# Groups of four batches: four down products in the four column tiles at once, without a total product, and the sum written in the slot of its first term

## The chip, the core and the metric

One core of a Trainium2 chip runs the kernel. The metric is the time of one execution on the device, in microseconds (us), lower is better. The kernel before takes 406.24 us, the median of three runs (406.03 to 406.3). Its inputs start in the chip's memory and its output ends there; nothing is timed on the host.

## What is computed

```python
# x (64, 128, 2048) f32;  weights (16, 128, 128);  A (8, 2048, 16);  B (8, 16, 2048), all f32
# condition: one of 16 per batch;  adapter: one of 3..7 per batch
y = x + einsum('bct,bcd->bdt', x, weights[condition])        # per batch: y = (W + 1)^T x
z = y + einsum('bnr,bor->bno', einsum('bni,bri->bnr', y, B[adapter]), A[adapter])
```

For each of the 64 batches this is a full 128 x 128 product over 2048 columns (y), a narrow product that brings 2048 columns down to rank 16 (v), and one that brings v up to 2048 columns again, added to y. Per batch 1 MiB of x is read and 1 MiB of z is written.

## The kernel before

**The work of one batch.** The columns are 16 chunks of 128. `mix` (line 297) makes y transposed, with a chunk of x as the weights and W + 1 as the moving operand, all in f32: 4 chunks fill one of three banks `y_ps`, and there are 4 such steps (g = 0 to 3). Each f32 product is two rows of the trace, so a step is 8 rows. ScalarE keeps each bank in `y_sb` (line 422). `down` (line 310) multiplies 16 chunks of y by `b_sel`, 16 columns wide: chunk c goes to column tile c mod 4 of the array, so each of the four tiles adds up a quarter of the sum in 16 rows of `part_cols`. VectorE copies this (line 495) and `total` (line 318), one f32 product with the matrix `spread`, adds the quarters and repeats the result 8 times over the 128 rows. VectorE splits that into three bf16 terms (`split_v`, lines 500 to 508). `up` (line 322) is 16 bf16 products of chunk c of `a_sel` and `v_terms` into the four banks `up_ps`. VectorE adds `y_sb` and `up_ps` into a z slot (`finish`, line 521). `a_sel` is a copy (line 516) of the wanted adapter from `a_stack`, which is built once at the start: `split_a` splits the adapters into three terms (lines 480 to 491) and `turn` (line 351) transposes them through PSUM.

**The order of the work.** Every engine has a list written out by hand. TensorE's for batch b (`step`, line 356) is: mix step 0 of b, down of b-1, up of b-2, mix step 1, total of b-1, mix steps 2 and 3. VectorE's is finish of b, split of b+1, pick of b+2's adapter, copy of part of b+2. GpSimd picks the weights W (line 229, it adds the identity) and B (line 235). SyncE issues all transfers on one queue: in its loop the load of x for batch b+6 once batch b+2 has been mixed (line 172), then the store of z of b once it is done (line 186). There are 4 slots of x, 4 of y and 4 of z; the z slots lie in the memory of `a_terms`, which is free after the start. The last two batches are made, finished and stored bank by bank (lines 333 and 579).

**Waits that the change touches.** A mix step waits until ScalarE has kept the bank that it writes. `keep` waits for z of the batch that held this y slot. `up` waits for its terms, its adapter, and until the sum of the batch before it is done (`z_done`), since there is only one `up_ps`. `finish` waits until the earlier store out of its z slot has landed.

Of the kernel before, what the change touches and what calls it, by code (L numbers as in the profile page):

```python
# [32 lines left out]
F32 = mybir.dt.float32  # L33
BF16 = mybir.dt.bfloat16
I32 = mybir.dt.int32

V_TERM = [1, 1, 1, 2, 2, 2, 3, 3]
A_TERM = [1, 2, 3, 1, 2, 3, 1, 2]


def cond_mix_adapter_kernel(nc, x, condition, adapter, mix_w, up_a, down_b, out):

# [8 lines left out]
    GROUPS = CHUNKS // 4  # L51
    BANK = 512
    EARLY = T - 4 * P
    SLOTS = 4
    BODIES = N // SLOTS
    LEAD = SLOTS + 2
# [4 lines left out]

    bank_of = [n % Y_BANKS for n in range(SLOTS * GROUPS)]
    bank_of[-1] = 1
# [8 lines left out]
    def banks_before(b):  # L72

        return WHOLE + (b - WHOLE) * GROUPS

    def wait(engine, sem, value):

        if not isinstance(value, int) or value > 0:
            engine.wait_ge(sem, value)

    with ExitStack() as ctx:
# [5 lines left out]

        x_sb = [sb(f"x_sb{s}", [C, T]) for s in range(SLOTS)]
        y_sb = [sb(f"y_sb{s}", [P, CHUNKS * D]) for s in range(SLOTS)]
# [3 lines left out]
        w_first = [sb(f"w_first{b}", [C, D]) for b in range(SLOTS)]  # L93
        b_all = sb("b_all", [P, ADAPTERS * CHUNKS * R])
        a_all = sb("a_all", [P, ADAPTERS * CHUNKS, R])
        a_rest = sb("a_rest", [P, ADAPTERS * CHUNKS, R])
        a_terms = sb("a_terms", [P, ADAPTERS * CHUNKS, TERMS, R], BF16)

        a_terms_flat = a_terms[:, :, :, :].rearrange("p m j r -> p (m j r)").bitcast(F32)
        z_sb = [a_terms_flat[:, s * T:(s + 1) * T] for s in range(SLOTS)]  # L100
# [6 lines left out]
        spread = sb("spread", [P, TERMS, R])  # L107
        minus_v1 = sb("minus_v1", [P, 1])
        minus_v2 = sb("minus_v2", [P, 1])
        part_sb = sb("part_sb", [P, D])  # L110
# [3 lines left out]
        v_terms = [sb(f"v_terms{s}", [P, D], BF16) for s in range(2)]  # L114
# [4 lines left out]

        part_cols, v_cols = v_ps[:, 0:D], v_ps[:, D:2 * D]  # L120
# [29 lines left out]
        a_ready_act = sem("a_ready_act")  # L150
# [459 lines left out]
```

## Time and profile before

| what | value |
|---|---|
| median of 3 runs | 406.24 us |
| span of the profiled execution | 404.4 us |
| lowest and highest run | 406.03, 406.3 us |
| TensorE busy | 386.0 us |
| VectorE, ScalarE, GpSimd busy | 300.0, 163.2, 63.3 us |
| granted clock of TensorE, mean | 0.996 |
| moved between memory and core | 137.77 MB, 341 GB/s over the span |
| transfer queues' packets | 94.3% of 16 engines' span |

The page gives no time of its own for the profiled execution beside its span; the median stands 1.84 us above the span, which is what lies around the first and last instruction. Busy times of TensorE are those of pipelined rows, whose ends overlap; distances between starts say what a row costs. A few records of matmuls can be missing.

### The profile page before, as it was taken

Reading aid. Unit: us, or ns where it says so; the run is one execution under the profiler, and the core shown is the slowest. Engines: PE = TensorE matmul, PEld = TensorE weight load, DVE = VectorE, ACT = ScalarE, POOL = GpSimd, SP = SyncE. Lnnn points to the kernel's source line nnn. Section 1 sums busy time; section 2 is a strip of 40 time slices with the busy share of each in tenths; the row PEclk is TensorE's granted clock in tenths of the full one; section 3 lists DMA queues with packets and bytes.
Section 4 is the critical chain, followed back from the end, with each engine's and each line's share of the span. In section 5 each row is a group of like instructions: output and inputs, shape, how many; then the busy total and the mean of one; then the engine's idle time right before and its main releaser. Section 6 shows DMA issues by size and latency. Waiting matters only on the chain.

```text
span 404.4 us, 14375 instructions
## 1 busy us (share of the span) xinstructions
PE 386.0 (95%) x5376; PEld 363.3 (90%) x5376; DVE 300.0 (74%) x478; ACT 163.2 (40%) x269; POOL 63.3 (16%) x150
## 2 busy tenths in 40 slices
PE   3899989999999999999999999999999999999992
PEld 3798889999999999999999999999999999999982
DVE  0977777787778777877786777778777877777785
ACT  1675333344334334433443343344334433443440
POOL 1711111111111111111111111111111111111100
PEclk9999999999999999999999999999999999999998
DMA  6984899999999999999999999999999999999837
GB/s 213 421 335 178 307 310 293 370 363 357 370 361 350 340 387 353 348 372 360 361 369 349 355 360 351 362 357 370 378 356 333 350 369 370 359 331 390 356 156 260
DMA packets 20607, 137.77 MB, mean 341 GB/s; under 512 B 2292, under 2 KB 2804, under 8 KB 4340
## 3 DMA queue, kind: packets, MB, share of 16 engines
q1 hardware_dynamic: 20596, 137.64, 94.3%
q8 instruction: 6, 0.10, 0.1%
q14 instruction: 5, 0.04, 0.0%
HBM read 70.52 MB, written 67.11 MB: 340 GB/s over the span
## 4 chain that ended last, share of the span: by engine, by line
PE 89%; DVE 3%; POOL 2%; DMA 2%; issue 1%; SPq 1%; ACT 0%; DVEq 0%; POOLq 0%
PE y_ps L297 55%; PE v_ps L310 15%; PE up_ps L322 15%; PE v_ps L318 4%; DMA w_first<-in_mix_w 1%; POOL spread L266 1%; DVE a_terms L521 1%; PE up_ps L351 1%; DVE a_terms L579 1%; ACT a_stack L433 0%; DVE a_sel L516 0%; DMA cond_sb<-in_condition 0%; SPq L176 0%; DVE v_rest L502 0%; POOLq L233 0%
## 5 line engine op out<-in xcount | busy, mean ns | idle before, releaser
L297 PE MATMUL y_ps<-w_sel,x_sb 128*128 128x128 f32 x2048 | 256.2, 279 | 6.4 <-POOL w_sel L241 6.3
L297 PEld LDWEIGHTS y_ps<-w_sel,x_sb 128*128 128x128 f32 x2048 | 241.6, 194 | 7.2 <-issue 7.0
L422 ACT COPY y_sb<-y_ps 128x512 f32<-128x512 f32 x256 | 150.3, 587 | 222.8 <-PE y_ps L297 222.7
L521 DVE TENSOR_TENSOR a_terms<-y_sb,up_ps 128x2048 f32<-128x2048 f32 x62 | 141.9, 2289 | 50.1 <-PE up_ps L322 50.1
L322 PEld LDWEIGHTS up_ps<-v_terms,a_sel 128*128 128x128 bf16 x1024 | 57.5, 98 | 16.3 <-issue 13.6
L322 PE MATMUL up_ps<-v_terms,a_sel 128*128 128x128 bf16 x1024 | 68.3, 220 | 3.2 <-DVE v_terms L508 2.3
L310 PE MATMUL v_ps<-y_sb,b_sel 128*16 128x128 f32 x2048 | 68.5, 274 | 1.4 <-issue 1.2
L229 POOL TENSOR_TENSOR w_sel<-w_all,ident 128x128 f32<-128x128 f32 x60 | 27.5, 458 | 208.1 <-PE y_ps L297 207.8
L310 PEld LDWEIGHTS v_ps<-y_sb,b_sel 128*16 128x16 f32 x2048 | 50.3, 96 | 9.4 <-issue 1.8
L516 DVE COPY a_sel<-a_stack 128x2048 bf16 x63 | 43.0, 683 | 0.6 <-ACT a_stack L433 0.6
L235 POOL COPY b_sel<-b_all 128x256 f32 x64 | 26.8, 419 | 102.1 <-PE v_ps L310 101.1
L495 DVE COPY part_sb<-v_ps 128x128 f32<-128x128 f32 x63 | 18.4, 291 | 29.6 <-PE v_ps L310 29.4
L508 DVE SCALAR_TENSOR_TENSOR v_terms<-v_second,minus_v,v_rest 128x128 bf16<-128x128 bf16 x64 | 27.2, 425 | 2.3
L318 PE MATMUL v_ps<-part_sb,spread 128*128 128x128 f32 x128 | 25.0, 277 | 0.5 <-ACT part_sb L472 0.4
L502 DVE SCALAR_TENSOR_TENSOR v_rest<-v_first,minus_v,v_ps 128x128 f32<-128x128 bf16 x64 | 22.2, 348 | 2.3
L318 PEld LDWEIGHTS v_ps<-part_sb,spread 128*128 128x128 f32 x128 | 19.4, 192 | 1.0 <-ACT part_sb L472 0.7
L505 DVE CAST v_second<-v_rest 128x128 bf16<-128x128 f32 x64 | 17.2, 269 | 2.2
L500 DVE CAST v_first<-v_ps 128x128 bf16<-128x128 f32 x64 | 18.2, 284 | 0.7 <-PE v_ps L318 0.6
L351 PE MATMUL up_ps<-ident_bf,a_terms 128*128 128x128 bf16 x128 | 7.8, 219 | 1.3 <-POOL spread L266 1.3
L351 PEld LDWEIGHTS up_ps<-ident_bf,a_terms 128*128 128x128 bf16 x128 | 7.4, 98 | 1.5 <-POOL spread L266 1.5
L433 ACT COPY a_stack<-up_ps 128x1024 bf16<-128x1024 bf16 x8 | 7.7, 1016 | 1.8 <-PE up_ps L351 1.8
L480 DVE CAST a_terms<-a_all 128x1024 bf16<-128x1024 f32 x2 | 1.5, 762 | 8.7 <-DMA a_all<-in_up_a 8.7
(29 smaller groups left out, 36.7 us busy)
## 6 DMA issues: line engine op xcount, KB each, us to landing
x_sb<-in_x SPq DMA_DIRECT2D x63, 1024.0 KB, 8.3
out_z<-a_terms SPq DMA_DIRECT2D x62, 1024.0 KB, 10.1
out_z<-a_terms SPq DMA_DIRECT2D x8, 256.0 KB, 3.0
a_all<-in_up_a SPq DMA_DIRECT2D x2, 512.0 KB, 7.0
b_all<-in_down_b SPq DMA_DIRECT2D x1, 1024.0 KB, 10.2
w_all<-in_mix_w SPq DMA_DIRECT2D x1, 1024.0 KB, 14.8
x_sb<-in_x SPq DMA_DIRECT2D x1, 768.0 KB, 4.2
w_first<-in_mix_w SPq DMA_DIRECT2D x4, 64.0 KB, 7.2
```

Source lines behind the costliest of these rows:

```text
L229: nc.gpsimd.tensor_tensor(w_sel[s][:, :], w_all[:, bass.ds(which * D, D)], ident[:, :], ALU.add).then_inc(w_ready, 1)
L235: nc.gpsimd.tensor_copy(b_sel[s][:, :], b_all[:, bass.ds(which * (CHUNKS * R), CHUNKS * R)]).then_inc(b_ready, 1)
L297: last = nc.tensor.matmul(y_ps[bank_of[n]][:, j * D:(j + 1) * D], x_sb[k][:, c * P:(c + 1) * P], w_sel[k % 2][:, :], start=True, stop=True)
L310: last = nc.tensor.matmul(part_cols[Q * t:Q * t + R, :], b_sel[k % 2][:, c * R:(c + 1) * R], y_sb[k][:, c * D:(c + 1) * D], start=(q == 0) ...
L318: nc.tensor.matmul(v_cols, spread[:, :, :].rearrange("p j r -> p (j r)"), part_sb[:, :], start=True, stop=True).then_inc(v_made, 1)
L322: return nc.tensor.matmul(up_ps[:, c * D:(c + 1) * D], a_sel[k % 2][:, c * P:(c + 1) * P], v_terms[k % 2][:, :], start=True, stop=True)
L351: last = nc.tensor.transpose(stack_ps[a % 2][:, c * P:(c + 1) * P], a_terms[:, a * CHUNKS + c, :, :].rearrange("p j r -> p (j r)"), ident_ ...
L422: nc.scalar.copy(y_sb[k][:, g * BANK:(g + 1) * BANK], y_ps[bank_of[k * GROUPS + g]][:, :]).then_inc(y_kept, 1)
L502: nc.vector.scalar_tensor_tensor(out=v_rest[:, :], in0=v_first[:, :], scalar=minus_v1[:, 0:1], in1=v_cols, op0=ALU.mult, op1=ALU.add).then ...
L508: nc.vector.scalar_tensor_tensor(out=v_terms[s][:, :], in0=v_second[:, :], scalar=minus_v2[:, 0:1], in1=v_rest[:, :], op0=ALU.mult, op1=AL ...
L516: nc.vector.tensor_copy(a_sel[s][:, :], a_flat[:, bass.ds(which * T, T)]).then_inc(a_ready, 1)
L521: nc.vector.tensor_tensor(z_sb[k], y_sb[k][:, :], up_ps[:, :], ALU.add).then_inc(z_done, 1)
```

## The change

Batches go in 16 groups of four. TensorE mixes group i and beside it does the down products of group i-1, all four batches at once, batch t in column tile t: for each chunk four products follow each other, one per batch and tile, and each tile adds up all 16 chunks of its own batch. `b_sel` now holds each chunk's 16 columns twice, so a tile's weights are 32 columns wide and v comes out in both halves of its 32 rows. `total`, `spread`, `part_sb` and its copy are gone. VectorE splits the four v at once, in 5 instructions per group (4 per batch before). ScalarE then puts the terms together: four copies of 32 rows per batch (`place`), 16 per group. The four up products of group i-1 stand between mix steps of group i. z is written where y was, so there are 8 slots of y and none of z; `keep` now waits until the store out of its slot has landed, which `finish` did before. SyncE's order per group is load, load, store, load, store, load, store, store. A load is still issued once the batch four before it, which held its slot, has been mixed. The load of `b_all` comes after those of batches 2 and 3. At the start the down and up products of batches 0 to 3 no longer stand among the transposes; at the end the down product of the last four batches and all four of their up products come after the last mix step.

```diff
-    bank_of = [n % Y_BANKS for n in range(SLOTS * GROUPS)]
-    bank_of[-1] = 1
+    bank_of = [n % Y_BANKS for n in range(Y_SLOTS * BANKS)]      # X_SLOTS 4, Y_SLOTS 8, NG 16, BANKS 4
...
-        b_sel = [sb(f"b_sel{s}", [P, CHUNKS * R]) for s in range(2)]
+        b_sel = [sb(f"b_sel{t}", [P, CHUNKS, 2, R]) for t in range(GROUP)]
...
@@ sync
+            def turn(i, half):
+                ahead, behind, s = GROUP * (i + 1), GROUP * (i - 1), GROUP * half
+                load(ahead, 0)
+                load(ahead + 1, 1)
+                store(behind, s)
+                load(ahead + 2, 2)
+                store(behind + 1, s + 1)
+                load(ahead + 3, 3)
+                store(behind + 2, s + 2)
+                store(behind + 3, s + 3)
...
@@ gpsimd
-            with pool.Fori(1, BODIES) as i:
-                for k in range(SLOTS):
-                    select_w(i * SLOTS + k, k % 2)
-                    select_b(i * SLOTS + k, k % 2)
+            with pool.Fori(1, NG) as i:
+                b = i * GROUP
+                select_w(b, 0)
+                select_w(b + 1, 1)
+                for k in range(GROUP):
+                    select_b(b + k, i, k)
+                select_w(b + 2, 0)
+                select_w(b + 3, 1)
...
@@ tensor
-            def total(b):
-                pe.wait_ge(part_kept, b + 1)
-                nc.tensor.matmul(v_cols, spread[:, :, :].rearrange("p j r -> p (j r)"), part_sb[:, :],
-                                 start=True, stop=True).then_inc(v_made, 1)
+            def down(i, half):
+                pe.wait_ge(y_kept, BANKS * GROUP * (i + 1))
+                pe.wait_ge(b_ready, GROUP * (i + 1))
+                for c in range(CHUNKS):
+                    for t in range(GROUP):
+                        last = nc.tensor.matmul(
+                            v_cols[Q * t:Q * t + Q, :], b_sel[t][:, c, :, :].rearrange("p o r -> p (o r)"),
+                            y_sb[GROUP * half + t][:, c * D:(c + 1) * D], start=(c == 0), stop=(c == CHUNKS - 1),
+                            tile_position=(0, Q * t))
+                last.then_inc(down_made, 1)
...
-                mix(b, k, 0, landed)
-                down(b - 1, (k - 1) % SLOTS)
-                up(b - 2, (k - 2) % SLOTS)
-                mix(b, k, 1)
-                total(b - 1)
-                mix(b, k, 2)
-                mix(b, k, 3)
+            def group(i, half):
+                b, behind, landed, s = i * GROUP, (i - 1) * GROUP, i * 16 + 16, GROUP * half
+                mix(b, s, 0, landed)
+                mix(b, s, 1)
+                down(i - 1, 1 - half)
+                mix(b, s, 2)
+                mix(b, s, 3)
+                mix(b + 1, s + 1, 0, landed)
+                mix(b + 1, s + 1, 1)
+                up(behind, 0)
+                mix(b + 1, s + 1, 2)
+                mix(b + 1, s + 1, 3)
+                mix(b + 2, s + 2, 0, landed)
+                up(behind + 1, 1)
+                mix(b + 2, s + 2, 1)
+                mix(b + 2, s + 2, 2)
+                mix(b + 2, s + 2, 3)
+                up(behind + 2, 2)
+                mix(b + 3, s + 3, 0, landed)
+                mix(b + 3, s + 3, 1)
+                mix(b + 3, s + 3, 2)
+                up(behind + 3, 3)
+                mix(b + 3, s + 3, 3)
...
             turn(0)
             turn(1)
-            down(0, 0)
             mix(2, 2, 0, 16)
             mix(2, 2, 1)
             turn(2)
             turn(3)
...
+            group(1, 1)
+            with pe.Fori(1, NG // 2) as p:
+                group(p * 2, 0)
+                group(p * 2 + 1, 1)
+            down(NG - 1, 1)
+            up(N - 4, 0)
+            up(N - 3, 1)
+            up_by_bank(N - 2, 2)
+            up_by_bank(N - 1, 3)
...
@@ scalar
-                if g == 0:
-                    wait(act, z_done, b - SLOTS + 1)
+                if g == 0:
+                    wait(act, z_stored[slot], stored)
...
+            def place(i, t, last):
+                if last:
+                    act.wait_ge(v33_made, i + 1)
+                    nc.scalar.copy(v_terms[t][3 * Q:, :], v_33[Q * t:Q * t + Q, :]).then_inc(v_placed, 1)
+                else:
+                    act.wait_ge(v12_made, i + 1)
+                    for q in range(3):
+                        nc.scalar.copy(v_terms[t][Q * q:Q * q + Q, :], v_12[Q * t:Q * t + Q, :])
+            def group(i, half, stored):
+                b, s = i * GROUP, GROUP * half
+                keep(b, s, 0, stored)
+                keep(b, s, 1)
+                keep(b, s, 2)
+                place(i - 1, 0, False)
+                place(i - 1, 0, True)
+                keep(b, s, 3)
+                for t in range(1, GROUP):
+                    keep(b + 1, s + 1, t - 1, stored)
+                    place(i - 1, t, False)
+                    place(i - 1, t, True)
+                keep(b + 1, s + 1, 3)
+                for k in range(2, GROUP):
+                    for g in range(BANKS):
+                        keep(b + k, s + k, g, stored)
...
@@ vector
+            def split_v(i):
+                dve.wait_ge(down_made, i + 1)
+                wait(dve, v_placed, GROUP * i)
+                nc.vector.tensor_copy(v_first[:, :], v_cols).then_inc(v1_made, 1)
+                dve.wait_ge(v1_made, i + 1)
+                nc.vector.scalar_tensor_tensor(out=v_12[:, :], in0=v_first[:, :], scalar=minus_odd[:, 0:1],
+                                               in1=v_cols, op0=ALU.mult, op1=ALU.add).then_inc(v12_made, 1)
+                nc.vector.tensor_tensor(v_rest[:, :], v_cols, v_first[:, :], ALU.subtract).then_inc(rest_split, 1)
+                dve.wait_ge(rest_split, i + 1)
+                nc.vector.tensor_copy(v_second[:, :], v_rest[:, :]).then_inc(v2_made, 1)
+                dve.wait_ge(v2_made, i + 1)
+                nc.vector.tensor_tensor(v_33[:, :], v_rest[:, :], v_second[:, :], ALU.subtract
+                                        ).then_inc(v33_made, 1)
-                wait(dve, z_stored[k], stored)
                 dve.wait_ge(up_made, b + 1)
-                nc.vector.tensor_tensor(z_sb[k], y_sb[k][:, :], up_ps[:, :], ALU.add).then_inc(z_done, 1)
+                nc.vector.tensor_tensor(y_sb[slot], y_sb[slot], up_ps[:, :], ALU.add).then_inc(z_done, 1)
+            def group(i, half):
+                split_v(i)
+                for k in range(GROUP):
+                    finish(i * GROUP + k, GROUP * half + k)
+                    pick_a(i * GROUP + k + 2, k % 2)
...
+            split_v(NG - 1)
+            finish(N - 4, GROUP)
+            pick_a(N - 2, 0)
+            finish(N - 3, GROUP + 1)
+            pick_a(N - 1, 1)
+            finish_by_bank(N - 2, GROUP + 2)
+            finish_by_bank(N - 1, GROUP + 3)
```

## Rows read from the trace of the kernel before

**Rows 1.** The page, its first part: busy us (share) and instructions.

```profile
PE 386.0 (95%) x5376; PEld 363.3 (90%) x5376; DVE 300.0 (74%) x478; ACT 163.2 (40%) x269; POOL 63.3 (16%) x150
```

**Rows 2.** The chain that ended last, by line, as shares of the span.

```profile
PE y_ps L297 55%; PE v_ps L310 15%; PE up_ps L322 15%; PE v_ps L318 4%; DMA w_first<-in_mix_w 1%; POOL spread L266 1%; DVE a_terms L521 1%; PE up_ps L351 1%; DVE a_terms L579 1%; ACT a_stack L433 0%; DVE a_sel L516 0%; DMA cond_sb<-in_condition 0%; SPq L176 0%; DVE v_rest L502 0%; POOLq L233 0%
```

**Rows 3.** TensorE's timeline, steady part: start us, us, instruction, count.

```profile
203.55 2.84 PE L297 MATMUL y_ps<-w_sel,x_sb 128*128 128x128 f32 x24
206.32 1.07 PE L310 MATMUL v_ps<-y_sb,b_sel 128*16 128x128 f32 x32
207.32 1.07 PE L322 MATMUL up_ps<-v_terms,a_sel 128*128 128x128 bf16 x16
208.22 1.11 PE L297 MATMUL y_ps<-w_sel,x_sb 128*128 128x128 f32 x8
209.17 0.39 PE L318 MATMUL v_ps<-part_sb,spread 128*128 128x128 f32 x2
```

**Rows 4.** The chain in order of time: two mix pieces 51 batches apart.

```profile
86.78 2.68 PE y_ps L297 x24
...
384.96 2.68 PE y_ps L297 x24
```

**Rows 5.** TensorE's timeline, start and first batches.

```profile
33.30 1.06 PE L297 MATMUL y_ps<-w_sel,x_sb 128*128 128x128 f32 x8
34.19 1.06 PE L322 MATMUL up_ps<-v_terms,a_sel 128*128 128x128 bf16 x16
...
36.17 2.05 PE L297 MATMUL y_ps<-w_sel,x_sb 128*128 128x128 f32 x16
38.06 0.39 PE L318 MATMUL v_ps<-part_sb,spread 128*128 128x128 f32 x2
...
42.15 1.05 PE L322 MATMUL up_ps<-v_terms,a_sel 128*128 128x128 bf16 x16 [0.87 <-DVE a_terms L521]
...
54.89 0.49 PE L310 MATMUL v_ps<-y_sb,b_sel 128*16 128x128 f32 x9 [1.21 <-issue]
```

**Rows 6.** VectorE's timeline, start, then a sum each of batches 1 and steady.

```profile
21.69 1.28 DVE L525 COPY a_stack<-up_ps 128x1024 bf16<-128x1024 bf16 x2
...
39.73 2.28 DVE L521 TENSOR_TENSOR a_terms<-y_sb,up_ps 128x2048 f32<-128x2048 f32 x1
...
208.49 2.29 DVE L521 TENSOR_TENSOR a_terms<-y_sb,up_ps 128x2048 f32<-128x2048 f32 x1 [0.75 <-PE up_ps L322]
```

**Rows 7.** Groups by line and form: count, busy us, mean ns, idle before.

```profile
L422 ACT COPY y_sb<-y_ps 128x512 f32<-128x512 f32 x256 | 150.3, 587 | 222.8 <-PE y_ps L297 222.7
...
L310 PEld LDWEIGHTS v_ps<-y_sb,b_sel 128*16 128x16 f32 x2048 | 50.3, 96 | 9.4 <-issue 1.8
...
L502 DVE SCALAR_TENSOR_TENSOR v_rest<-v_first,minus_v,v_ps 128x128 f32<-128x128 bf16 x64 | 22.2, 348 | 2.3
...
L318 PEld LDWEIGHTS v_ps<-part_sb,spread 128*128 128x128 f32 x128 | 19.4, 192 | 1.0 <-ACT part_sb L472 0.7 <-DVE part_sb L495 0.3
```

**Rows 8.** The tail, all engines: a small ScalarE copy and the last sums.

```profile
395.65 0.27 ACT L472 COPY part_sb<-v_ps 128x128 f32<-128x128 f32 x1 [2.44 <-PE v_ps L310]
...
398.38 2.48 DVE L579 TENSOR_TENSOR a_terms<-y_sb,up_ps 128x512 f32<-128x512 f32 x4 [0.56 <-PE up_ps L322]
```

**Rows 9.** SyncE's transfers, steady: start us, us of issue.

```profile
205.68 0.34 SPq L172 DMA_DIRECT2D x_sb<-in_x  x1
206.28 0.35 SPq L186 DMA_DIRECT2D out_z<-a_terms  x1
```

**Rows 10.** Issue to landing of loads, then of stores, 200 to 240 us.

```profile
DMA to landing us min/median/max: 7.3/8.0/8.3
DMA to landing us min/median/max: 9.2/9.9/10.2
```

**Rows 11.** Stretches: us, engines' busy us (count), PE clock, DMA share, GB/s.

```profile
10.00:20.00 10.00, 8.52 (x81) 7.99 (x79) 9.79 (x13) 6.88 (x10) 7.60 (x16) 1.00 1.01 419
...
200.00:250.00 50.00, 50.00 (x717) 47.01 (x717) 37.54 (x62) 19.65 (x34) 7.51 (x18) 1.00 1.00 360
```

More of the change, by code:

```diff
@@ L166, in lot, with load @@
             return slice(part * LOT, (part + 1) * LOT)
+        MASKED = 4 + 1 + TILES
         @block.sync
         def _(sp):
-            def load(b, slot):
-                wait(sp, y_made, GROUPS * (b - SLOTS + 1))
-                sp.dma_start(x_sb[slot][:, :], x[b, :, :]).then_inc(x_loaded[slot], 16)
+            def load(b, k):
+                wait(sp, y_made, BANKS * (b - X_SLOTS + 1))
+                sp.dma_start(x_sb[k][:, :], x[b, :, :]).then_inc(x_loaded[k], 16)
             def load_w(b):
@@ L297, in mix @@
                     last = nc.tensor.matmul(y_ps[bank_of[n]][:, j * D:(j + 1) * D],
[L298 removed]
+                                            x_sb[slot % X_SLOTS][:, c * P:(c + 1) * P], w_sel[slot % 2][:, :],
                                             start=True, stop=True)
                 last.then_inc(y_made, 1)
[L302 to L313 removed]
@@ L382, in _ @@
             turn(3)
[L383 removed]
             mix(2, 2, 2)
+            mix(2, 2, 3)
             turn(4)
             turn(5)
[L387 removed]
+            mix(3, 3, 0, 16)
+            mix(3, 3, 1)
             turn(6)
             turn(7)
[L390 to L393 removed]
+            mix(3, 3, 2)
+            mix(3, 3, 3)
             pe.wait_ge(stacked_dve, ADAPTERS)
             pe.wait_ge(stacked_act, ADAPTERS)
[L396 to L409 removed]
+            group(1, 1)
[7 more added lines that the diff above has]
+            up_by_bank(N - 1, 3)
         groups_of = {term: [j for j in range(TERMS) if A_TERM[j] == term] for term in (1, 2, 3)}
@@ L453, in _ @@
             keep(2, 2, 2)
+            keep(2, 2, 3)
             stack(4)
             stack(5)
-            keep(2, 2, 3)
+            keep(3, 3, 0)
+            keep(3, 3, 1)
             stack(6)
             stack(7)
-            keep(3, 3, 0)
-            keep(3, 3, 1)
-            act.wait_ge(stacked_dve, ADAPTERS)
-            act.wait_ge(stacked_act, ADAPTERS)
-            nc.scalar.copy(a_sel[1][:, :], a_flat[:, bass.ds(adapter_1 * T, T)]).then_inc(a_ready_act, 1)
             keep(3, 3, 2)
             keep(3, 3, 3)
-            with act.Fori(1, BODIES) as i:
-                for k in range(SLOTS):
-                    for g in range(GROUPS):
-                        keep(i * SLOTS + k, k, g)
-            act.wait_ge(part_made, N)
-            nc.scalar.copy(part_sb[:, :], part_cols).then_inc(part_kept, 1)
+            group(1, 1, 0)
+            with act.Fori(1, NG // 2) as p:
+                group(p * 2, 0, p * 16)
+                group(p * 2 + 1, 1, p * 16)
+            for t in range(GROUP):
+                place(NG - 1, t, False)
+                place(NG - 1, t, True)
         @block.vector
@@ L523, in stack, with finish_by_bank @@
+            def finish_by_bank(b, slot):
+                for g in range(BANKS):
+                    cols = slice(g * BANK, (g + 1) * BANK)
+                    dve.wait_ge(up_made, finished_before(b) + g + 1)
+                    nc.vector.tensor_tensor(y_sb[slot][:, cols], y_sb[slot][:, cols], up_ps[:, cols],
+                                            ALU.add).then_inc(z_done, 1)
             def stack(a):
```

290 lines of the change are left out of this document (97 added, 193 removed).

## The prediction

> **What bounds the kernel now.** I read the busy times first, then the chain, then TensorE's timeline of one batch, then the transfers. TensorE is busy 95% of the span, VectorE 74% [rows 1]. The chain that ended last runs nearly whole through TensorE, 55% in mix, 15% each in down and up, and 4% in the total product [rows 2]. In the timeline the pieces of a batch follow each other with no idle time noted [rows 3]. Two mix pieces 51 batches apart start at 86.78 and 384.96 us: 298.18 / 51 = 5.847 us per batch [rows 4]. So the steady part costs what TensorE's list costs, and what a piece costs is the distance from its start to the next one's.
>
> 24 mix rows of the chain span 2.68 us [rows 4], 0.1117 each, so a mix step of 8 rows is 0.894. From starts [rows 3]: 24 mix rows before a down take 2.77, so 0.09 goes into the change to column tiles. The down takes 1.00: 32 rows, four tiles side by side, so 8 rounds. An f32 row of 128 columns costs 0.1117 in a mix, and I take a round, which streams as many, at 0.11: 8 rounds are 0.88 and leaving the tiles costs the other 0.12. At most a round is 1.00 / 8 = 0.125, with nothing for leaving. The up takes 0.90. The 8 mix rows after an up take 0.95, 0.055 over their price. In the start one up follows a mix directly: 34.19 - 33.30 = 0.89, so that change is free; 16 mix rows after a down take 38.06 - 36.17 = 1.89, 0.10 over 16 x 0.1117 [rows 5]. The total is the rest: 5.847 - 2.77 - 1.00 - 0.90 - 0.95 = 0.225, two rows of a mix.
>
> **The steady part after.** One group of four batches on TensorE:
> - mix: 16 steps, 128 rows x 0.1117 = 14.30.
> - up: 4 x 0.90 = 3.60, and 4 x 0.055 behind them = 0.22.
> - down: 64 products, 128 rows, 32 rounds x 0.11 = 3.52; into the tiles 0.09, out of them 0.12, then 0.10 in the first mix rows: 0.31. With rounds of 0.125 and nothing for leaving it would be 0.36 more, 5.4 over 15 groups: the upper end.
> - total: none.
>
> Sum 21.95 us, against 4 x 5.847 = 23.39. Of the 1.44 gained, 4 x 0.225 = 0.90 is the total and the rest is that tiles are entered once and not four times. The number of down rows does not change: the four tiles worked side by side before too.
>
> **Does something wait inside a group?** I lay the group on a clock from its first mix row. Mix steps 0 and 1 end at 1.8, the down runs to 5.5. Split: VectorE sees the end of a product about 0.1 after the row's end (up begins 207.32, 1.07 long, finish begins 208.49 [rows 3, 6]), so it starts near 5.6; five operations of at most 0.35 each [rows 7] end by 7.3. ScalarE's keep of step 2 ends near 7.2 (0.59 each [rows 7]); four `place` copies follow. No row is a copy of 32 rows of the array; the nearest is 128 x 128 in 0.27 [rows 8], which I take, with nothing as the lower end and 0.59, a copy four times as long, as the upper. Four are 1.1, done at 8.3. Up 0 comes after mix steps 2, 3, 0, 1 at 5.5 + 0.1 + 3.6 = 9.1: hidden by 0.8. The other twelve copies stand between keeps of the second batch, one keep and four copies (1.7) beside one mix step (0.9) or up (0.9); TensorE may run three banks ahead of ScalarE and there are two ups in this stretch, so at 0.27 nothing shows. At 0.59 each the three lots would be 3.8 longer, some 2 of it uncovered, 15 x 2 = 30 us; a copy's time goes with its columns in the rows there are (128 in 0.27, 512 in 0.59), so I take the near one. VectorE's new work is less than its old: 5 operations per group for 16, and 4 copies of part are gone.
>
> The tight place is `up` after `up`. An up needs the sum before it. Up's last row starts at 0; it is 0.22 long, finish starts at 0.33, takes 2.29, and TensorE restarts 0.13 later (the sum begun 39.73, 2.28 long, ends 42.01, up begins 42.15 [rows 5, 6]): 2.75. Between stand three mix steps, 0.056 + 0.055 + 2.68 = 2.79. So the wait is between nothing and some 0.1, three times a group; 15 groups x 0.3 = 4.5 at most. I take 0. GpSimd's wider copy of B (twice the columns) and its order leave it mostly idle (63 of 404 us now [rows 1]): the W of batch 3 is picked when batch 1 is mixed, a batch ahead.
>
> **The transfers.** They look full: 16 engines at share 1.00 and 360 GB/s from 200 to 250 us, while loads alone at the start moved 419 GB/s [rows 11]. A group moves 8 x 1.049 MB = 8.39 MB; in 21.95 us that is 382 GB/s. At 419 a MiB takes 2.50 us. A store is issued 0.60 after its load and lands 9.9 after issue against 8.0 [rows 9, 10], so 2.5 after the load: a store behind a load runs at full rate. The next load lands 5.85 - 2.5 = 3.35 later: a load behind a store loses 0.85. Yet landings keep to 8 and 10 us and TensorE never waits for x, though engines at share 1.00 have no reserve to hold this balance. Either that 0.85 is elastic (it fills what time is there), or it is a price. As a price: the new order L L S L S L S S has three loads behind stores, 8 x 2.50 + 3 x 0.85 = 22.55 per group, 0.6 over TensorE. Transfers then fall behind by 0.6 per group; the first wait is ScalarE's keep for the store out of its slot. The first store of a group is issued about 12.8 into it (finish of the first sum), its slot is wanted at 21.9 + 1.1, with 5 more us until keep delays an up: some 15 us against a landing of 10. So 5 of 15 x 0.6 = 9 us are covered and 4 stay. I take 1, nearer to elastic, since landings do not drift; ends 0 and 4 here, more as a rival.
>
> **Start.** Transfers and mixes of batches 0 and 1 stay. The turns wait for VectorE, which is done with splitting at 21.69 and has stacked one adapter at about 22.3 [rows 6]. After that TensorE has six turns, 16 rows each like an up, 6 x 0.9, and six mix steps, 6 x 0.89: ends at 22.4 + 10.8 = 33.2. The removed downs, `spread` and totals stood in waits or go later. The 1.2 us in which TensorE waited for nothing shown [rows 5], once in the first pass of the loop body, I keep and, the body being twice as long, round up to 1.5 (0 to 3).
>
> **End.** From the end T of the last mix step: keep and its handover 0.9; down 3.5, and 0.3 to VectorE; first two operations of the split 0.7; copies and the split's rest together 1.3, handover 0.1: up 60 starts at T + 6.9. Two whole sums follow with no mix to cover them: 0.85 to the last row, 0.33, 2.29, 0.13 is 3.6 each: T + 14.1. Sum 61 ended at T + 14.0, the pick after it takes 0.7, so the sums by bank start at T + 14.7: 8 banks in 2 x 2.4 = 4.8 [rows 8], T + 19.5. The last one before ended at 400.86 with the span at 404.4, so 3.5 more for the last store [rows 8]: T + 23.0. The same stretch took 11 us before (span less the last mix step, about 393.4). So the end gives back 12 us, 3.9 of which is only work moved out of the batches.
>
> **Sum.** 33.2 + 15 x 21.95 + 1.5 + 1 = 365.0 = T. With 23.0 the span is 388.0. Between span and median lie 406.24 - 404.4 = 1.84. Predicted: 389.8, 16.4 us or 4% under the median.
>
> **Rivals.**
> A. *The transfers are the bound.* The 0.85 is a price per load behind a store or even per store, or 360 GB/s is the ceiling. For it: share 1.00 for 300 us. Against: no wait for x anywhere, 419 GB/s at the start, landings that don't grow. With 8.39 MB at 360 GB/s a group takes 23.3, 1.35 over TensorE; 15 x 1.35 = 20.3, less 5 covered, is 15.3: 389.8 - 1 + 15.3 = 404. With 0.85 per store (23.4 a group) the same; with three per group 4 us in place of 1, so 393. I place this case at 395 to 404.
> The Trainium skill, "DMA: Bandwidth & Descriptors", section "Where 436 GB/s comes from", states that for transfers between HBM and SBUF the HBM side, about 358 GB/s per core, binds. By that figure the estimate would be 404, this rival's upper end; the steady rate of 360 agrees with it and the 419 of the start does not.
>
> B. *The wider weights of the down show.* A weight load of 16 columns is 96 ns long, one of 128 columns 192 [rows 7], 0.86 ns per column. 16 more columns are 14 ns, and if the four tiles' loads are not covered by the round 4 x 14 = 55 ns come on each: 32 x 0.055 = 1.8 per group, x 16 = 28, so 418, slower than before. It decides from 16.4 / (16 x 32) = 32 ns per round. Against: a mix row loads 128 columns in each 0.1117, as many as four tiles of 32.
>
> C. *The up waits and ScalarE's copies show.* 0.1 to 0.5 us at the tight place and small copies that cost 0.35 instead: 3 x 0.3 x 15 = 14, so 403 at worst; typically 395.
>
> That it doesn't do what it says: in-place sums or copies that cross rows of the array cost twice. A sum of 2 x 2.29 against three mix steps would add 2.29 three times a group, 103 us in all; no row speaks for it.
>
> **Chances.** Forecast 0.57, between 385 and 393. A 0.25. C 0.10. B and other slower ways 0.08. Within 0.2% of before, which is about what a measurement of this kernel can't tell from no change, only the upper edge of A and C falls: 0.04. Slower 0.09, faster 0.87. The range from 384 (no fetch wait, nothing for transfers, a handover less in the tail) to 403 leaves 0.1 at each end or a little less.
>
> **What would show it.** The distance from one down to the next is 21.9 (A, C: 23 or more; B: down longer than 3.7). The down takes 3.6 in one piece. Up's idle time released by VectorE's finish stays under 0.1 in the mean. GB/s in the steady part near 380; if it stays at 360 with ScalarE's keep or TensorE released by transfers, A holds. The first group starts near 33 and the last mix ends near 365. I am wrong in kind if TensorE's steady rows show idle time, or if ScalarE instead of TensorE releases the up products.

## The result, and the profile after

The changed kernel takes 399.47 us (median of 4 runs, 399.24 to 400.17) against 406.13 us for the kernel before (405.14 to 406.3): ratio 0.9848, 95% interval 0.9823 to 0.9873. It is faster, since the whole interval lies below 1, but the gain is 1.6% (6.7 us) and not the 4% forecast. The time lies in the wide range given (384 to 403) and outside the 385 to 393 in which the forecast itself was placed. The profiled execution took 400.17 us, the longest of the four, and has a span of 398.4 us; 388.0 was forecast for the span.

The page of the changed kernel, parts 1 (busy us, share of the span, instructions) and 4 (the chain, by engine):

```profile
PE 368.7 (93%) x5248; PEld 358.1 (90%) x5248; DVE 228.0 (57%) x239; ACT 230.9 (58%) x523; POOL 73.0 (18%) x142
...
PE 58%; ACT 24%; issue 10%; DVE 4%; DMA 2%; SPq 1%; DVEq 0%; ACTq 0%
```

Against [rows 1], TensorE has 128 products and 17 us less, VectorE 72 us less, ScalarE 68 us more. The chain, which ran almost whole through TensorE before [rows 2], now spends 24% on ScalarE. TensorE's timeline of the steady part (start us, us, what, count, idle before with its releaser; answers to [rows 3]):

```profile
306.42 3.70 PE L315 MATMUL v_ps<-y_all,b_sel 128*32 128x128 f32 x128
310.05 3.84 PE L304 MATMUL y_ps<-w_sel,x_sb 128*128 128x128 f32 x32
313.73 1.06 PE L322 MATMUL up_ps<-v_terms,a_sel 128*128 128x128 bf16 x16
314.62 2.90 PE L304 MATMUL y_ps<-w_sel,x_sb 128*128 128x128 f32 x24
317.35 1.06 PE L322 MATMUL up_ps<-v_terms,a_sel 128*128 128x128 bf16 x16
318.25 1.11 PE L304 MATMUL y_ps<-w_sel,x_sb 128*128 128x128 f32 x8
319.77 2.05 PE L304 MATMUL y_ps<-w_sel,x_sb 128*128 128x128 f32 x16 [0.42 <-ACT y_all L429]
...
329.05 3.70 PE L315 MATMUL v_ps<-y_all,b_sel 128*32 128x128 f32 x128
```

Every piece has the forecast size but one. From the first up to the second is 317.35 - 313.73 = 3.62; from the second to the third, which starts at 321.66, is 4.31, with a wait for ScalarE's `keep` in it. The idle time noted is 0.42, but the lost time is longer: after the 8 mix rows at 318.25, which cost 0.95, the next row could start at 319.20 and starts at 319.77, 0.57 late, and the 16 rows from there take 1.89 where 16 x 0.1117 = 1.79 is their price. This comes once per group: the waits of TensorE in the whole span (what waited, for whom: us in total, times, longest) are

```profile
PE y_ps L304 <- ACT y_all L429: 6.1, 15, 0.4
PE up_ps L322 <- DVE y_all L545: 4.9, 2, 2.5
```

So downs stand 22.63 and 22.59 apart, by turns, where 21.95 was forecast. ScalarE's timeline in one such group shows why it is late:

```profile
85.13 0.58 ACT L429 COPY y_all<-y_ps 128x512 f32<-128x512 f32 x1 [4.13 <-PE y_ps L304]
85.74 0.91 ACT L439 COPY v_terms<-v 32x128 bf16<-32x128 bf16 x3
86.67 0.29 ACT L435 COPY v_terms<-v 32x128 bf16<-32x128 bf16 x1
86.98 1.07 ACT L429 COPY y_all<-y_ps 128x512 f32<-128x512 f32 x2
...
91.17 0.58 ACT L429 COPY y_all<-y_ps 128x512 f32<-128x512 f32 x1
91.78 0.91 ACT L439 COPY v_terms<-v 32x128 bf16<-32x128 bf16 x3
92.70 0.29 ACT L435 COPY v_terms<-v 32x128 bf16<-32x128 bf16 x1
93.02 1.56 ACT L429 COPY y_all<-y_ps 128x512 f32<-128x512 f32 x3
```

From 85.74 to 94.6 it works without a pause. A lot of four copies takes 86.98 - 85.74 = 1.24, 0.31 each; the four lots and the keeps between them fill the 7.3 us up to 93.02. The keep begun there (step 3 of the group's second batch) frees the bank that TensorE wants for step 2 of the third, and TensorE restarts, as that keep ends:

```profile
93.66 2.05 PE L304 MATMUL y_ps<-w_sel,x_sb 128*128 128x128 f32 x16 [0.42 <-ACT y_all L429]
```

The groups by form:

```profile
L439 ACT COPY v_terms<-v 32x128 bf16<-32x128 bf16 x192 | 56.8, 296 | 7.6 <-DVE v L526 4.7
...
L315 PEld LDWEIGHTS v_ps<-y_all,b_sel 128*32 128x32 f32 x2048 | 54.9, 110 | 2.8 <-ACT y_all L429 0.9
```

The end, TensorE's timeline (of the last sums, VectorE's):

```profile
373.19 3.86 PE L315 MATMUL v_ps<-y_all,b_sel 128*32 128x128 f32 x128 [0.68 <-ACT y_all L429]
379.07 1.69 PE L322 MATMUL up_ps<-v_terms,a_sel 128*128 128x128 bf16 x16 [2.02 <-ACT v_terms L435]
383.23 1.86 PE L322 MATMUL up_ps<-v_terms,a_sel 128*128 128x128 bf16 x16 [2.47 <-DVE y_all L545]
387.57 3.77 PE L322 MATMUL up_ps<-v_terms,a_sel 128*128 128x128 bf16 x32 [2.47 <-DVE y_all L545]
...
388.19 4.87 DVE L551 TENSOR_TENSOR y_all<-y_all,up_ps 128x512 f32<-128x512 f32 x8 [0.17 <-PE up_ps L322]
```

With T, the end of the last mix step, at 373.19 - 0.9 = 372.3, the three ups start at T + 6.8, + 10.9 and + 15.3, the last sum ends at 393.06, and the span ends 5.3 later. Stretches of the changed kernel (us; busy us and count of PE, PEld, DVE, ACT, POOL; granted clock; DMA share; GB/s; answers to [rows 11]):

```profile
150.00:200.00 50.00, 49.16 (x736) 47.85 (x727) 28.25 (x31) 29.34 (x69) 10.24 (x19) 1.00 0.99 378
...
388.00:391.00 3.00, 3.00 (x29) 2.64 (x27) 2.83 (x6) 0.00 (x0) 0.00 (x0) 0.50 0.91 372
...
394.00:397.00 3.00, 0.00 (x0) 0.00 (x0) 0.00 (x0) 0.00 (x0) 0.00 (x0) 0.50 1.00 311
```

**Where the 10.4 us over the forecast span went.** The first group starts at 31.8 (33.2 forecast): -1.4. The fetch wait is 1.31, not 1.5, and transfers cost nothing, not 1: -1.2. Fifteen groups are 0.66 too long each (22.61 less 21.95): +9.9. The end is 398.4 - 372.3 = 26.1 and not 23.0: +3.1. Sum +10.4. The execution with this span took 1.77 us more than it (1.84 forecast), and 0.70 more than the median of 399.47, so on the median it is +9.7. The 1.84 itself came from a median and a span that need not belong to one execution.

### The profile page after: what moved, and what is told of

It is laid out like the page before. It is cut to its first block, busy times and chain, and to the rows that moved or that the text cites. A ratio compares the mean times of both kernels' runs of the same rounds, so it can differ in the third digit from the quotient of the medians.

```text
span 398.4 us, 13660 instructions
## 1 busy us (share of the span) xinstructions
PE 368.7 (93%) x5248; PEld 358.1 (90%) x5248; DVE 228.0 (57%) x239; ACT 230.9 (58%) x523; POOL 73.0 (18%) x142
## 4 chain that ended last, share of the span: by engine, by line
PE 58%; ACT 24%; issue 10%; DVE 4%; DMA 2%; SPq 1%; DVEq 0%; ACTq 0%
PE y_ps L304 34%; PE v_ps L315 15%; ACT v_terms L439 11%; PE up_ps L322 8%; ACT y_all L429 8%; ACT v_terms L435 5%; DMA y_all<-in_up_a 2%; PE up_ps L353 1%; DVE y_all L545 1%; DVE y_all L551 1%; DVE y_all L509 0%; DMA cond_sb<-in_condition 0%; DVE a_terms L513 0%; SPq L178 0%; DVE a_terms L511 0%
## 5 line engine op out<-in xcount | busy, mean ns | idle before, releaser
L304 PE MATMUL y_ps<-w_sel,x_sb 128*128 128x128 f32 x2048 | 253.6, 280 | 14.6 <-POOL w_sel L256 6.4
L429 ACT COPY y_all<-y_ps 128x512 f32<-128x512 f32 x256 | 145.0, 588 | 141.2 <-PE y_ps L304 134.9
L545 DVE TENSOR_TENSOR y_all<-y_all,up_ps 128x2048 f32<-128x2048 f32 x62 | 141.8, 2287 | 90.2 <-PE up_ps L322 90.2
L322 PEld LDWEIGHTS up_ps<-v_terms,a_sel 128*128 128x128 bf16 x1024 | 65.0, 101 | 8.8 <-ACT v_terms L435 5.0
L439 ACT COPY v_terms<-v 32x128 bf16<-32x128 bf16 x192 | 56.8, 296 | 7.6 <-DVE v L526 4.7
L315 PE MATMUL v_ps<-y_all,b_sel 128*32 128x128 f32 x2048 | 59.4, 273 | 0.7 <-ACT y_all L429 0.7
L248 POOL COPY b_sel<-b_all 128x512 f32 x64 | 39.6, 619 | 105.2 <-PE v_ps L315 75.1
L315 PEld LDWEIGHTS v_ps<-y_all,b_sel 128*32 128x32 f32 x2048 | 54.9, 110 | 2.8 <-ACT y_all L429 0.9
L524 DVE CAST v_first<-v_ps 128x128 bf16<-128x128 f32 x16 | 4.7, 291 | 57.1 <-PE v_ps L315 57.1
L435 ACT COPY v_terms<-v 32x128 bf16<-32x128 bf16 x64 | 18.8, 295 | 0.8
L532 DVE TENSOR_TENSOR v<-v_rest,v_second 128x128 bf16<-128x128 f32 x16 | 7.3, 455 | 0.6
L526 DVE SCALAR_TENSOR_TENSOR v<-v_first,minus_odd,v_ps 128x128 bf16<-128x128 bf16 x16 | 5.6, 348 | 0.6
```

The source lines that it names most:

```text
L248: nc.gpsimd.tensor_copy(b_sel[k][:, :, :, :], b_all[:, bass.ds(which * (CHUNKS * R), CHUNKS * R)].rearrange("p (c o r) -> p c o r", o=1, r ...
L304: last = nc.tensor.matmul(y_ps[bank_of[n]][:, j * D:(j + 1) * D], x_sb[slot % X_SLOTS][:, c * P:(c + 1) * P], w_sel[slot % 2][:, :], start ...
L315: last = nc.tensor.matmul(v_cols[Q * t:Q * t + Q, :], b_sel[t][:, c, :, :].rearrange("p o r -> p (o r)"), y_sb[GROUP * half + t][:, c * D: ...
L322: return nc.tensor.matmul(up_ps[:, c * D:(c + 1) * D], a_sel[k % 2][:, c * P:(c + 1) * P], v_terms[k][:, :], start=True, stop=True)
L429: nc.scalar.copy(y_sb[slot][:, g * BANK:(g + 1) * BANK], y_ps[bank_of[n]][:, :]).then_inc(y_kept, 1)
L435: nc.scalar.copy(v_terms[t][3 * Q:, :], v_33[Q * t:Q * t + Q, :]).then_inc(v_placed, 1)
```

## Experiments

Theory 1: ScalarE's copies cost 0.31 each, one lot too many stands ahead of a keep, and without that TensorE's list is the bound as forecast. The rival: the transfers, whose engines show a share of 0.96 to 0.99 from 100 to 350 us, set the pace, so that time won elsewhere is given back. The ratios are against the kernel before on the same chip (404.91, 405.68 or 405.98 us).

**place3_later: the fourth lot of copies goes behind the keep that was late.**

```diff
-                for t in range(1, GROUP):
+                for t in range(1, GROUP - 1):
                     keep(b + 1, s + 1, t - 1, stored)
                     place(i - 1, t, False)
                     place(i - 1, t, True)
+                keep(b + 1, s + 1, 2)
                 keep(b + 1, s + 1, 3)
...
                         keep(b + k, s + k, g, stored)
+                        if (k, g) == (2, 0):
+                            place(i - 1, GROUP - 1, False)
+                            place(i - 1, GROUP - 1, True)
```

> The changed kernel with one group of ScalarE's instructions moved: the four copies for batch 3 come after the keep of mix step 0 of the group's third batch, not before the keep of step 2 of the second. Theory 1, ScalarE's list makes TensorE wait once per group (0.42 us idle and about 0.2 us more to get going, in each of 15 groups): the wait goes, a group takes 21.95 to 22.0 us where it took 22.6, and the time falls by 14 x 0.65 = 9 us, to 390. Theory 2, the transfers hold the groups at 22.6 (about 372 GB/s) and the wait on ScalarE only marks it: another wait of the same size shows up, the group stays at 22.5 or more and the time within 2 us of 399.5. Theory 3, only the recorded idle time counts: 22.2 per group, 394.

388.86 us (388.56 to 389.31), ratio 0.9600 (0.9577 to 0.9623), span 387.1. TensorE's timeline of this kernel:

```profile
297.87 3.70 PE L315 MATMUL v_ps<-y_all,b_sel 128*32 128x128 f32 x128
...
308.80 1.06 PE L322 MATMUL up_ps<-v_terms,a_sel 128*128 128x128 bf16 x16
309.69 2.90 PE L304 MATMUL y_ps<-w_sel,x_sb 128*128 128x128 f32 x24
312.43 1.06 PE L322 MATMUL up_ps<-v_terms,a_sel 128*128 128x128 bf16 x16
...
319.82 3.70 PE L315 MATMUL v_ps<-y_all,b_sel 128*32 128x128 f32 x128
```

and its stretch from 100 to 150 us:

```profile
100.00:150.00 50.00, 50.00 (x791) 48.95 (x790) 28.87 (x33) 29.05 (x68) 9.93 (x18) 1.00 0.99 390
```

No wait is left in the group; downs are 21.95 and 21.91 apart. The work is the same, only one lot of four copies has another place, and T comes at 361.7 in place of 372.3: of the 10.6 us, 15 x 0.68 = 10.2 are the groups and 0.4 is the fetch wait (0.91 in place of 1.31). The transfers followed: in the mean of 80 to 340 us they moved 373 GB/s in the changed kernel and 382 here, both at a share of 0.98. The rival, that the transfers set the pace of the changed kernel, falls. But the transfers are not far behind. In the changed kernel ScalarE waits for a store to land 7 times, 4.8 us in all; here it waits 14 times, 33.1 us in all, 13 of them 1.7 to 3.3 us long, one in each group from the third on. None of this reaches TensorE.

The forecast of 389.8 is nearly this kernel's time, and in part by luck: T comes 3.3 us before the forecast 365.0 (the start some 1.5, nothing for transfers 1.0, the fetch 0.6, the groups 0.3), and the end takes 25.4 us, 2.4 more than forecast. Only the groups agree by themselves.

**one_copy_less: in the kernel after, the second batch's lot has three copies in place of four** (its third copy of 32 rows is left out from the second group on, so the terms of an earlier batch stand there).

```diff
-                    for q in range(3):
+                    for q in range(3 if t != 1 or (isinstance(i, int) and i == 0) else 2):
```

> The changed kernel, in ScalarE's old order, with 11 of the 12 copies that stand before the late keep: from the second group on the third copy for batch 1 is left out, so a third of one batch's terms keeps an older value. If the length of ScalarE's list up to that keep sets the wait, one copy (0.31 us from start to start) less makes the wait 0.42 - 0.31 = 0.11, a group takes 22.3 us where it took 22.6, and the time falls by 13 x 0.31 = 4, to 395.5. If the wait came from somewhere else (the moment of the down product, a store), it stays at 0.42 and the time at 399.5.

395.19 us (394.71 to 398.21), ratio 0.9762 (0.9712 to 0.9811). Downs stand 22.34 and 22.28 apart, 0.30 less than after. Taking 0.31 of ScalarE's time ahead of the keep gives 0.30 per group back, so the length of ScalarE's list up to that keep sets the wait. The forecast's 0.27 per copy is 0.04 under the measured 0.31, and 16 copies x 0.04 = 0.64 is close to the whole loss of 0.66 per group.

**before_two_totals: in the kernel before, the total product is issued twice.**

```diff
                 pe.wait_ge(part_kept, b + 1)
+                nc.tensor.matmul(v_cols, spread[:, :, :].rearrange("p j r -> p (j r)"), part_sb[:, :],
+                                 start=True, stop=True)
                 nc.tensor.matmul(
```

> The kernel before with the total product issued twice per batch (the same result written twice). It prices the part that the change removed. If TensorE's list is the bound, 64 x 0.225 = 14.4 us more than before, 420.5, and a period of 6.07 us per batch. If the transfers were the bound of the kernel before (engines at share 1.00), some of it is hidden: under 5 us more.

419.32 us (417.46 to 419.69), ratio 1.0341 (1.0305 to 1.0376). In the two-total kernel's timeline from down to down, 212.34 to 218.41, a batch takes 6.07:

```profile
209.12 0.39 PE L318 MATMUL v_ps<-part_sb,spread 128*128 128x128 f32 x2
209.34 0.39 PE L320 MATMUL v_ps<-part_sb,spread 128*128 128x128 f32 x2
...
212.34 1.07 PE L310 MATMUL v_ps<-y_sb,b_sel 128*16 128x128 f32 x32
...
218.41 1.07 PE L310 MATMUL v_ps<-y_sb,b_sel 128*16 128x128 f32 x32
```

That is 5.847 + 0.225: a total costs what the forecast took for it. 0.225 x 64 = 14.4, all of which shows. If transfers had been the bound before, something of it would have been hidden. Its engines still show a share of 1.00, now at 349 GB/s:

```profile
100.00:150.00 50.00, 50.00 (x688) 47.35 (x687) 37.65 (x58) 19.41 (x34) 7.39 (x16) 1.00 1.00 349
```

**half_down: place3_later with half of the down's sum left out** (32 of a group's 64 products).

```diff
-                for c in range(CHUNKS):
+                for c in range(CHUNKS // 2):
...
-                            y_sb[GROUP * half + t][:, c * D:(c + 1) * D], start=(c == 0), stop=(c == CHUNKS - 1),
+                            y_sb[GROUP * half + t][:, c * D:(c + 1) * D], start=(c == 0), stop=(c == CHUNKS // 2 - 1),
```

> place3_later with the down product over chunks 0 to 7 only; what is left out is half of the down sum. TensorE's list per group becomes 21.95 - 16 rounds x 0.11 = 20.2 us, with the same transfers. If the 0.85 us that a load behind a store loses is elastic, the period follows TensorE down to 20.2 us (415 GB/s), 16 x 1.76 = 28 us under place3_later. If it is a price, the period stops at 8 x 2.50 + 3 x 0.85 = 22.55 us with waits for loads or stores. If 360 GB/s were a ceiling, 23.3.

363.55 us in a single run. Up to about 154 us downs are 20.16 to 20.21 apart, TensorE's price without half of the down; later 20.3 to 20.86, 20.5 in the mean. TensorE now waits for ScalarE's keep 4 times (up to 0.7 us), and ScalarE for a store to land 29 times (30.9 us in all, up to 2.9). 60 to 140 us of it:

```profile
60.00:140.00 80.00, 80.00 (x1015) 78.54 (x1013) 52.07 (x52) 53.97 (x127) 16.73 (x31) 1.00 1.01 414
```

So the transfers of this kernel still speed up to some 410 GB/s: 8.39 MB in 20.5 us per group. From these waits I take them for the next bound, 1.4 us per group below TensorE's 21.93. It came a little earlier than expected: the time is 25.3 us under place3_later, not 28.

**down_in_two: place3_later with the down of a group in two halves, a mix step between them.**

```diff
-                down(i - 1, 1 - half)
+                down(i - 1, 1 - half, range(CHUNKS // 2))
                 mix(b, s, 2)
+                down(i - 1, 1 - half, range(CHUNKS // 2, CHUNKS))
                 mix(b, s, 3)
```

> place3_later with the down product in two halves of chunks and a mix step between them, the same products in all. It prices the way into and out of the column tiles, of which the change saved three per four batches. By the forecast's terms 0.09 + 0.12 + 0.10 = 0.31 us per group more, 22.25 for 21.93, 15 x 0.31 = 4.7 us, 393.5. If the 0.10 in the mix rows after a down is no cost of the tiles, 3.2 us. If only the total's removal mattered and tile changes are free, nothing.

393.76 us (393.23 to 394.27), ratio 0.9709 (0.9679 to 0.9740). From the start of one group's first half to the next it is 22.24 to 22.29, 0.33 more for one more way into the column tiles and out. This kernel's timeline:

```profile
212.46 1.95 PE L315 MATMUL v_ps<-y_all,b_sel 128*32 128x128 f32 x64
214.35 1.16 PE L304 MATMUL y_ps<-w_sel,x_sb 128*128 128x128 f32 x8
215.44 1.96 PE L315 MATMUL v_ps<-y_all,b_sel 128*32 128x128 f32 x64
217.32 2.94 PE L304 MATMUL y_ps<-w_sel,x_sb 128*128 128x128 f32 x24
```

A half takes 1.89 and the whole down took 3.63, so 16 rounds cost 1.74, 0.109 each, and leaving the tiles costs 1.89 - 1.74 = 0.15 (0.11 and 0.12 forecast); the mix step of 8 rows between them takes 1.09 and not 0.894. The forecast had 0.31 (0.12 + 0.10 + 0.09). The Trainium skill, "TensorEngine Tiling (Array Packing)", section "Key Properties", says that a change of tiling mode drains the engine. The 0.33 agrees with it in that the change costs time; what happens inside the engine no run shows. In the kernel before, an up and not a mix step followed each down, without the 0.10 in a mix step's first rows, so each of the three entries that the change saved was worth some 0.2 and not 0.33.

**tail_by_bank: place3_later with the last four batches' ups and sums bank by bank.**

```diff
-    WHOLE = N - 2
+    WHOLE = N - GROUP
...
-            up(N - 4, 0)
-            up(N - 3, 1)
+            up_by_bank(N - 4, 0)
+            up_by_bank(N - 3, 1)
...
-            finish(N - 4, GROUP)
+            finish_by_bank(N - 4, GROUP)
```

(and `finish_by_bank` for N - 3 likewise)

> place3_later with all four last batches (not two) made, finished and stored bank by bank, so that the up of a batch runs beside the sum of the one before. The tail of the changed kernel, from the end of the last mix step to the end, took 26.1 us. Here VectorE's sums follow each other: up 60 starts 6.8 after the last mix, 0.5 to the first sum at half clock, then 16 banks in 9.8 and two picks of 0.7, 3.5 for the last store: 22 us, 4 less than place3_later. If the half clock makes TensorE the slower of the two (an up of 16 rows took 1.7 us beside a sum of 2.4), nothing more is lost. Rival: the bank-wise waits cost as much as they save (0.2 each, 16 of them): 1 less or none.

385.92 us (385.2 to 386.32), ratio 0.9527 (0.9503 to 0.9551): the fastest kernel here, 2.9 under place3_later where 4 was expected. VectorE's timeline of its end:

```profile
369.29 2.48 DVE L555 TENSOR_TENSOR y_all<-y_all,up_ps 128x512 f32<-128x512 f32 x4 [0.95 <-PE up_ps L322]
...
372.29 2.48 DVE L555 TENSOR_TENSOR y_all<-y_all,up_ps 128x512 f32<-128x512 f32 x4
...
375.28 4.87 DVE L555 TENSOR_TENSOR y_all<-y_all,up_ps 128x512 f32<-128x512 f32 x8
```

VectorE has hardly a gap from the first sum on, and the stores of these batches leave a bank at a time. The sums end at 380.15; the span ends 3.95 later.

**warm_tail: place3_later with f32 products that nobody reads in the tail's waits** (12 ahead of up 60, 10 ahead of 61, 10 ahead of 62), to keep TensorE busy.

> place3_later with f32 products that nobody reads put where TensorE waits in the tail: 12 behind the last down, 10 behind each of the first two ups (24 and 20 rows, 2.7 and 2.2 us, for waits of 2.0 and 2.5). In place3_later the ups of the tail have the granted clock at the lower level: 1.86 us long for 16 rows against 1.06. If that is what made the tail 3 us longer than forecast, ups 61 to 63 take 0.9 each again, two of them on the way to the end, and the time falls by 2 x 0.8 = 1.6 plus about 0.3 in the last bank, to 387. If the tail is set by VectorE's sums and hand-overs alone, nothing changes (388.9).

389.91 us (389.39 to 389.95), ratio 0.9611 (0.9583 to 0.9640): no gain over place3_later's 0.9600, where 2 us were expected. The mean granted clock from 362 to 388 us is 0.90. Its timeline:

```profile
369.92 1.06 PE L322 MATMUL up_ps<-v_terms,a_sel 128*128 128x128 bf16 x16
...
373.45 1.05 PE L322 MATMUL up_ps<-v_terms,a_sel 128*128 128x128 bf16 x16 [0.19 <-DVE y_all L557]
...
376.98 1.05 PE L322 MATMUL up_ps<-v_terms,a_sel 128*128 128x128 bf16 x16 [0.18 <-DVE y_all L557]
```

Up to up is 3.53 at the upper level (2.4 GHz). In place3_later, whose products of the same shape last 1.86 instead of 1.05 at the lower one (1.2 GHz), it is 3.54, then 4.34:

```profile
368.46 1.07 PE L322 MATMUL up_ps<-v_terms,a_sel 128*128 128x128 bf16 x16 [2.02 <-ACT v_terms L435]
372.00 1.86 PE L322 MATMUL up_ps<-v_terms,a_sel 128*128 128x128 bf16 x16 [2.47 <-DVE y_all L549]
376.34 3.77 PE L322 MATMUL up_ps<-v_terms,a_sel 128*128 128x128 bf16 x32 [2.47 <-DVE y_all L549]
```

So a slow up costs 0.8. Of the 0.8 that the higher clock gains, the unread products lose 0.7 again: up 60 starts 6.55 after the last down's start (363.37), and 5.87 after it in place3_later (362.59). The last sum ends 18.90 after that down's start against 19.24, and then the stores take 5.7 us in place of 5.3.

**tail_all: tail_by_bank with 12 unread products ahead of up 60, one behind each bank of ups (not the last batch's), and the last two picks of A on ScalarE.**

> tail_by_bank, with unread products in TensorE's waits (12 behind the last down, one behind each bank of an up) and with the last two picks of the adapter on ScalarE, which is idle there. In tail_by_bank VectorE stops twice for a pick of 0.69 between sums, and TensorE's ups run at the lower clock level but beside longer sums. Expected: the two picks go, 2 x 0.6 = 1.2 us, and the higher clock gives 0.3 at the first and last bank: 384.4 against 385.9. If ScalarE's picks (1.9 us for 2048 columns, as one at the start) come too late for up 62, the gain is under 0.5.

386.23 us (386.0 to 387.56), ratio 0.9535 (0.9504 to 0.9566): the same as tail_by_bank, where 1.5 less was expected. The sums end at 379.68, 0.5 earlier, and the span ends 4.7 later and not 3.95. What VectorE saves the last stores take back. The last two land 4.2 us after their issue, against 3.5 in tail_by_bank, and SyncE needs 0.64 to 0.67 us to issue each, against 0.33 to 0.40. All 16 quarter stores, 4.19 MB, leave from 370.5 to 384.4 here, 302 GB/s in the mean, and from 370.0 to 384.1 in tail_by_bank, 297. This mean holds the slow beginning and the last landing; from 376 to 378 us of tail_by_bank the same kind of store moves 394 GB/s.

**small_store_61: place3_later, of batches 60 and 61 only the first quarter is stored** (the rest of their output isn't written).

```diff
-                store(b, b % Y_SLOTS)
+                sp.wait_ge(z_done, b + 1)
+                sp.dma_start(out[b, :, :BANK], y_sb[b % Y_SLOTS][:, :BANK]).then_inc(z_stored[b % Y_SLOTS], 16)
```

> place3_later with the stores of batches 60 and 61 cut to their first quarter, so three quarters of their output stay unwritten. In place3_later and the changed kernel the end comes 5.3 us after VectorE's last sum, in the kernel before 3.5. If the last stores queue behind the 1 MiB store of batch 61, which is issued at the moment the sums by bank begin (3 MiB then go out in some 8 us, 349 and 311 GB/s in the stretches after), that distance falls by 0.75 MiB at 400 GB/s, about 1.9 us, to 3.5 as before; the last sum itself ends at the same place. If the longer distance belongs to the last eight stores alone (2 KiB rows, one every 0.6 us), it stays at 5.3.

387.69 us in a single run; the last sum ends at 381.76, 0.07 before place3_later's, the span 4.1 later instead of 5.3 (3.5 was expected if batch 61's store were all of it). Of the 1.8 us by which the last stores exceed the 3.5 forecast, 1.2 is waiting behind batch 61's whole store of 1 MiB, and 0.6 is left with that out of the way. Where that rest comes from stays open. The transfer engines were full while the eight quarter stores left, at a rate below the 394 GB/s above:

```profile
380.00:383.00 3.00, 0.03 (x1) 0.00 (x0) 1.76 (x3) 0.00 (x0) 0.00 (x0) 0.50 1.07 302
```

## Why the prediction was right and wrong

**TensorE's list: right.** The group sum of 21.95 is measured in place3_later at 21.93. Its terms hold: down 3.63 in one piece (3.64 forecast), of it 0.109 per round and 0.15 for leaving (0.11 and 0.12), ups 0.90, total 0.225, way into and out of tiles 0.33 (0.31). The wait of an up for the sum before it, taken at nothing, is nothing.

**ScalarE: here the prediction failed.** The step is the sentence that "at 0.27 nothing shows". Two things went wrong in it. The term was mis-sized: a copy of 32 x 128 starts 0.31 after the one before, against 0.27, the length of one 128 x 128 copy out of PSUM [rows 8]; the copy lasts 0.296, and the next starts 0.014 after its end. And ScalarE's list was weighed (a keep and four copies, 1.7, beside a step of 0.9) instead of laid on TensorE's clock, where the forecast's own numbers show that there was no slack. TensorE wants the bank for step 2 of the third batch at 9.1 + 0.9 + 2.74 + 0.9 + 0.95 = 14.6. Before that bank is free, ScalarE has 16 copies and five keeps to do from 7.2 on: 7.2 + 16 x 0.27 + 5 x 0.59 = 14.5. So 0.27 was about the highest price that hides, and by this sum each 0.01 more costs 16 x 0.01 x 15 = 2.4 us: at 0.31 the bank comes free at 15.1, 0.5 late. With the slower first rows behind a wait and ScalarE's handover this became the measured 0.66, 9.9 us over 15 groups, most of the 10.4. The sign of wrongness that the forecast named for itself, idle time in TensorE's steady rows, is what showed. Of rival C one half holds, that small copies cost more (0.35 supposed, 0.31 measured); its other half, a wait of the ups, is nothing. It said 395 to 403, which holds the measured time, and got a chance of 0.10.

**The transfers: the value taken, 1, should have been the lower end, 0.** The 0.85 us that a load behind a store lost is elastic in the range of these runs: from 80 to 340 us the transfers moved 347 GB/s with two totals, 359 before, 373 after, 382 in place3_later and 404 in half_down, at shares of 1.00, 1.00, 0.98, 0.98 and 1.00. The wait that the prediction named first, ScalarE's keep for the store out of its slot, does show, and stays covered. Rival A falls. So does the figure that it quoted: by the Trainium skill, "DMA: Bandwidth & Descriptors", section "Where 436 GB/s comes from", about 358 GB/s binds. This trace holds 378 over 50 us, and the measurement decides. The estimate of 404 that the rival drew from that figure used 360, not 358; with 358 its own sum gives 406. The Trainium skill, "HBM Reference", section "Specifications (TRN2)", puts a core that streams alone at about 425 GB/s. The 414 of half_down agrees with that.

**Rival B: refuted.** A weight load of 32 columns lasts 110 ns against 96 for 16 [rows 7], as worked out, but a round of four tiles still costs 0.11.

**The start: forecast 1.4 us too late.** The turns were laid behind VectorE's splitting, kept at 21.69 [rows 6]; it is done by 20.14 in the changed kernel:

```profile
20.14 1.27 DVE L556 COPY a_stack<-up_ps 128x1024 bf16<-128x1024 bf16 x2
```

The turns and mix steps behind it had the sizes taken. The loop's first pass cost 1.31, 1.5 forecast.

**The end: 3.1 short, in two terms.** Whole ups were costed at the upper clock. In the tail TensorE idles 2 to 2.5 us before each, the granted clock is 0.50, the lower level (rows of 388 to 397 us), and the starts are 4.16 and 4.34 apart for 3.6: 1.3. And 3.5 from the last sum to the end was read off a tail whose stores were spread out [rows 8]; here it is 5.3: 1.8, of which 1.2 is 61's store, still under way, and 0.6 stays open.

## What to carry to other kernels

When a change moves work onto an engine that was idle, lay its list in program order on a clock beside that of the engine that waits for it, and ask which item must be done by when: here a share of 58% busy and a wait of 0.66 us per group went together, and moving four copies behind one keep gave 10.2 us back in the groups. A copy of 32 x 128 cost as much here as one of 128 x 128; price small copies by their count, from start to start. Don't read a DMA share of 1.00 as the ceiling, and find the ceiling by shortening the bound engine's work instead.

## What the runs showed of the hardware that I had not expected

- DMA engines at a share near 1.00 moved anything from 349 to 414 GB/s, following the pace that the compute engines set. The quarter stores alone, in stretches of 2 us of the two kernels with the whole tail by bank, went at 296 to 404 GB/s, at shares of 1.02 to 1.09. How a load behind a store comes to take longer when there is time was not found; no run here tells it.
- ScalarE's copy of 32 x 128 bf16 within SBUF takes 296 ns, no less than one of 128 x 128 f32 out of PSUM (0.27), and one starts 0.31 us behind the other.
- TensorE's granted clock fell to 0.50 in a tail where it waited 2 to 2.5 us ahead of each up. Unread products in those waits held the ups at the upper level, and won nothing: up 60 came 0.7 later, and the last stores took 5.7 us in place of 5.3.
